# Feed-forward as a per-tile pipeline with early weights, and row-group value products in the wide attention

### What does this kernel compute?

```python
def _L0_ffn_ref(x, w1, b1, gamma, beta, w2, b2):      # F = 2048
    def activation_quant(x):
        scale = 127.0 / jnp.clip(jnp.max(jnp.abs(x), axis=-1, keepdims=True), EPS, None)
        return jnp.clip(jnp.round(x * scale), -128.0, 127.0) / scale
    def bitlinear(x, w, b):                            # weights ternary, one scale each
        return jnp.einsum('bsd,fd->bsf', activation_quant(x), weight_quant(w)) + b
    h = bitlinear(x, w1, b1)
    h = jax.nn.gelu(h, approximate=False)
    h = layernorm(h, gamma, beta)
    return bitlinear(h, w2, b2)

def _L1_attn_ref(hidden_states, w_q, w_k, w_v, w_o):   # 16 heads of 128, 4 key/value heads
    ...
    scores = jnp.einsum('bhqd,bhkd->bhqk', q, k) / jnp.sqrt(jnp.asarray(HD, dt))
    probs = jax.nn.softmax(scores + bias, axis=-1)
    out = jnp.einsum('bhqk,bhkd->bhqd', probs, v)
...
x = x + _L0_attn_ref(_layernorm(x, axis=-1), ...)
x = x + _L0_ffn_ref(_layernorm(x, axis=-1), ...)
x = x + _L1_xattn_ref(_layernorm(x, axis=-1), ...)
x = x + _L1_attn_ref(_layernorm(x, axis=-1), ...)
```

### What does the change do?

The first feed-forward gets its own function, `feed_forward_normed`. Its w1, gamma, beta and b1 are loaded in the block of the attention in front of it, into a part of BIG that the attention's raw weights have left. b1 comes in as three rows of a matmul (high and low part, against rows of 1/scale), so no engine adds it. Gelu reads PSUM and sums its row on the way; a Square pass gives the variance; the inverse root is a power on GpSimd; the norm is folded into one scale per row of `(h - mu) * gamma + beta * sigma`. A ring of three tiles replaces the whole hidden array.

In the wide attention the score of each head lands on its own 32 partitions, so the turned probabilities need one copy and no zeroed array; each value product contracts over the 32 rows of one batch, and the outputs of the four batches lie in four banks.

```diff
-                sm = softmax_parts("wa", stack, float(1.0 / np.sqrt(np.float32(HD1))), 2, False, True)
-                PV_BANKS = (4, 5, 6, 7)
+                sm = softmax_parts("wa", stack, float(1.0 / np.sqrt(np.float32(HD1))), 2, False, False)
+                PV_BANK = 4
...
-                                last = pe.matmul(PS[:, SCORE_BANK[t % 2], at:at + S], qT[:, g, b, :],
-                                                 kT[:, g, b * S:(b + 1) * S], start=True, stop=True)
+                                for h in range(GH):
+                                    lo = h * S
+                                    last = pe.matmul(PS[lo:lo + S, SCORE_BANK[t % 2], at:at + S],
+                                                     qT[:, g, b, lo:lo + S], kT[:, g, b * S:(b + 1) * S],
+                                                     start=True, stop=True)
...
-                            last = pe.matmul(
-                                PS[:, PV_BANKS[g], :], v[:, t, g * P:(g + 1) * P],
-                                sm["probsT"][:, t % 2, g * GH:(g + 1) * GH, :].rearrange("p h q -> p (h q)"),
-                                start=True, stop=True)
+                            cols = slice(g * P, (g + 1) * P)
+                            for b in range(BPT):
+                                rows = slice(b * S, (b + 1) * S)
+                                last = pe.matmul(PS[:, PV_BANK + b, cols], v[rows, t, cols],
+                                                 sm["probsT"][rows, t % 2, cols], start=True, stop=True)
...
-                    steps((2, score), (0, value), (1, lambda t: sm["turn"](pe, t)))
+                    steps((0, value), (1, lambda t: sm["turn"](pe, t)), (3, score))
...
+            def copy_turned(act, t):
+                act.wait_ge(turn_done, t + 1)
+                if t >= 2:
+                    act.wait_ge(pv_done, t - 1)
+                act.activation(probsT[:, t % 2, :], PS[:, TURN_BANK[t % 2], :], ACT.Copy).then_inc(spread_a, 1)
...
-                    steps((2, lambda t: sm["exp"](act, t)), (0, copy), (1, lambda t: sm["spread_scalar"](act, t)))
+                            act.activation(oT[:, g, t, :].rearrange("p (h b q) -> p b h q", h=GH, b=BPT),
+                                           PS[:, PV_BANK:PV_BANK + BPT, g * P:(g + 1) * P].rearrange(
+                                               "p b (h q) -> p b h q", h=GH), ACT.Copy).then_inc(o_copied, 1)
+                    steps((0, copy), (1, lambda t: sm["copy_turned"](act, t)), (2, lambda t: sm["exp"](act, t)))
...
-                    steps((1, lambda t: sm["after_exp"](dve, t)), (2, lambda t: sm["before_exp"](dve, t)),
-                          (1, lambda t: sm["spread_vector"](dve, t)))
+                    steps((1, lambda t: sm["after_exp"](dve, t)), (2, lambda t: sm["before_exp"](dve, t)))
```

More of the change, by code:

```diff
@@ L1049, in build, with softmax_parts @@
         SCORE_BANK, TURN_BANK = (0, 1), (2, 3)
-        def softmax_parts(name, stack, scale, mask, multiply, shared):
+        def softmax_parts(name, stack, scale, mask, multiply, spreads):
             comp = sb(name + "_comp", [P, 3, G * P], stack=stack)
@@ L1057, in softmax_parts @@
             sinv = sb(name + "_inv", [P, 3, 16], stack=stack)
-            probsT = sb(name + "_probsT", [P, 2, H, P], stack=stack)
+            probsT = sb(name + "_probsT", [P, 2, H, P] if spreads else [P, 2, G * P], stack=stack)
             clear_done = sem(name + "_clear")
@@ L1066, in softmax_parts @@
             turn_done = sem(name + "_turn")
-            spread_a, spread_v = sem(name + "_spread_a"), sem(name + "_spread_v")
+            spread_a = sem(name + "_spread_a")
             pv_done = sem(name + "_pv")
@@ L1119, in turn @@
                     pe.wait_ge(spread_a, t - 1)
-                    if shared:
-                        pe.wait_ge(spread_v, t - 1)
                 for g in range(G):
@@ L1142, in spread_scalar @@
                 before_spread(act, t)
-                spread(t, (0, 1) if shared else range(BPT), lambda o, i: act.activation(o, i, ACT.Copy)
+                spread(t, range(BPT), lambda o, i: act.activation(o, i, ACT.Copy)
                        ).then_inc(spread_a, 1)
-            def spread_vector(dve, t):
-                before_spread(dve, t)
-                spread(t, (2, 3), dve.tensor_copy).then_inc(spread_v, 1)
+            def copy_turned(act, t):
[3 more added lines that the diff above has]
+                act.activation(probsT[:, t % 2, :], PS[:, TURN_BANK[t % 2], :], ACT.Copy).then_inc(spread_a, 1)
             def values_ready(pe, t):
                 pe.wait_ge(spread_a, t + 1)
-                if shared:
-                    pe.wait_ge(spread_v, t + 1)
             return dict(clear=clear, begin=begin, before_exp=before_exp, exp=exp, after_exp=after_exp, turn=turn,
-                        spread_scalar=spread_scalar, spread_vector=spread_vector, values_ready=values_ready,
+                        spread_scalar=spread_scalar, copy_turned=copy_turned, values_ready=values_ready,
                         probsT=probsT, score_done=score_done, comp_done=comp_done, pv_done=pv_done)
@@ L1165, in steps, with early_inputs, load, clear @@
                         part(n + ahead)
+        BR = 96
+        def early_inputs(name, first):
+            stack = ExitStack()
+            F_AT = 3 * F
+            w1 = BIG[:, F_AT:F_AT + DC * F // 2].bitcast(BF16)
+            F_AT += DC * F // 2
+            gamma = BIG[:, F_AT:F_AT + F]
+            beta = BIG[:, F_AT + F:F_AT + 2 * F]
+            braw = BIG[0:BR, F_AT + 2 * F:F_AT + 3 * F]
+            brow = sb(name + "_brow", [BR, F], F32R, stack=stack, side="right")
+            w1_in, b_in, brow_in = sem(name + "_w1_in"), sem(name + "_b_in"), sem(name + "_brow_in")
+            cleared = sem(name + "_brow_clear")
+            brow_high, brow_done = sem(name + "_brow_high"), sem(name + "_brow_done")
+            def load(sp):
+                sp.wait_ge(cleared, 1)
+                for r in range(0, BR, 32):
+                    sp.dma_start(braw[r:r + 1, :], dram["b1"][0:1, :]).then_inc(brow_in, 16)
+                sp.dma_start(w1.rearrange("p (n k) -> p n k", n=FP), ternary[first].rearrange("n p k -> p n k")
+                             ).then_inc(w1_in, 16)
+                sp.dma_start(gamma, dram["gamma"]).then_inc(b_in, 16)
+                sp.dma_start(beta, dram["beta"]).then_inc(b_in, 16)
+            def clear(pool):
+                pool.memset(braw, 0.0).then_inc(cleared, 1)
+            def high(act):
+                act.wait_ge(brow_in, 48)
+                act.activation(brow[:, :], braw, ACT.Copy).then_inc(brow_high, 1)
+            def low(pool):
+                pool.wait_ge(brow_high, 1)
+                pool.tensor_tensor(brow[32:33, :], braw[32:33, :], brow[32:33, :], ALU.subtract
+                                   ).then_inc(brow_done, 1)
+            return dict(stack=stack, w1=w1.rearrange("p (c f) -> p c f", c=DC), gamma=gamma, beta=beta, brow=brow,
+                        w1_in=w1_in, b_in=b_in, brow_done=brow_done, load=load, clear=clear, high=high, low=low)
         def narrow_projections(name, use, cross, q, kT, v, bo, bias_done):
@@ L1177, in narrow_projections @@
                 if cross:
-                    raw = sb(name + "_wq", [P, DC, D], stack=stack)
+                    raw = BIG[:, DC * TOK:DC * (TOK + D)].rearrange("p (c n) -> p c n", c=DC)
                     wkv = sb(name + "_wkv", [P, 2 * D], stack=stack)
@@ L1181, in narrow_projections @@
                 else:
-                    raw = sb(name + "_wqkv", [P, DC, 3 * D], stack=stack)
+                    raw = BIG[:, DC * TOK:DC * (TOK + 3 * D)].rearrange("p (c n) -> p c n", c=DC)
                     wv = sb(name + "_wv", [P, DC, D], F32R, stack=stack)
@@ L1343, in _, with narrow_attend @@
                                               ).then_inc(v_copied, 1)
-        def narrow_attend(name, scale, mask, multiply, cross, q, kT, v, bias_done):
+        def narrow_attend(name, scale, mask, multiply, cross, q, kT, v, bias_done, early):
             stack = ExitStack()
@@ L1358, in narrow_attend @@
                 out_done, added = sem(name + "_out"), sem(name + "_added")
-                sm = softmax_parts(name, stack, scale, mask, multiply, False)
+                sm = softmax_parts(name, stack, scale, mask, multiply, True)
                 PV_BANK, OUT_BANK = (4, 5), (6, 7)
@@ L1365, in _ @@
                     sp.dma_start(wo_raw[:, :, :], dram["wo1x" if cross else "wo0a"]).then_inc(o_in, 16)
+                    if early:
+                        early["load"](sp)
                 @block.gpsimd
                 def _(pool):
+                    if early:
+                        early["clear"](pool)
                     sm["clear"](pool)
+                    if early:
+                        early["low"](pool)
                 @block.tensor
@@ L1427, in exp @@
                         sm["exp"](act, t)
```

(63 more changed lines are left out.)

259 lines of the change are left out of this document (added).

### Where does the old version spend its time?

The page is one execution under the profiler, slowest core; times in us unless marked ns, Lnnn a source line. Parts: engine busy times, 40 slices in busy tenths (PEclk is TensorE's granted clock), DMA queues, the critical chain, the costliest instruction groups (busy, mean ns, idle before and its releaser), DMA issues. The chain is left out here.

```text
span 1398.2 us, 20160 instructions
## 1 busy us (share of the span) xinstructions
PE 1182.4 (85%) x7810; PEld 871.5 (62%) x7810; DVE 931.3 (67%) x1535; ACT 675.8 (48%) x1182; POOL 421.4 (30%) x340
## 2 busy tenths in 40 slices
PE   4999999599999997987571166977699999799799
PEld 3566666388885885866430144656588887488555
DVE  5877777399995654338679996266575535566566
ACT  2556565488885442215365342434365514644273
POOL 0656565587770002010064770010055510000000
PEclk9999999799999997998886578979899988899899
DMA  4333341223324442000220001000111010145301
GB/s 164 127 117 128 113 131 59 56 73 95 103 61 136 151 150 106 0 32 3 105 114 0 0 1 54 7 33 3 61 46 53 23 46 1 51 174 211 121 8 53
DMA packets 64062, 103.88 MB, mean 74 GB/s; under 512 B 22400, under 2 KB 43232, under 8 KB 58848
## 3 DMA queue, kind: packets, MB, share of 16 engines
q1 hardware_dynamic: 63968, 102.59, 22.1%
HBM read 92.07 MB, written 10.50 MB: 73 GB/s over the span
## 5 line engine op out<-in xcount | busy, mean ns | idle before, releaser
L583 POOL TENSOR_TENSOR roped<-roped,turned 128x512 f32<-128x512 f32 x96 | 125.9, 1325 | 98.0 <-DVE turned L549 98.0
L1795 PE MATMUL PS<-ident,BIG 128*128 128x128 f32 x256 | 37.8, 311 | 73.4 <-DVE BIG L241 72.2
L256 PE MATMUL PS<-ident,HN 128*128 128x128 f32 x192 | 39.7, 353 | 53.1 <-DVE HN L201 32.6
L1795 PEld LDWEIGHTS PS<-ident,BIG 128*128 128x128 f32 x256 | 34.2, 162 | 78.7 <-issue 55.9
L549 DVE TENSOR_TENSOR roped<-PS,rope_q_sb 128x512 f32<-128x512 f32 x96 | 65.6, 684 | 16.6 <-ACT turned L489 12.6
L256 PEld LDWEIGHTS PS<-ident,HN 128*128 128x128 f32 x192 | 30.0, 182 | 67.9 <-DVE HN L201 25.0
L1873 ACT ACTIVATE f_hq<-PS,negm 128x512 bf16<-128x512 f32 x64 | 39.9, 690 | 66.8 <-PE PS L1795 66.8
L1782 PE MATMUL PS<-f_w,f_xq 128*128 128x512 bf16 x256 | 63.4, 405 | 8.4 <-ACT f_xq L267 8.4
L819 DVE TENSOR_REDUCE nmax<-PS 128x1 f32<-128x257 f32 x128 | 54.4, 425 | 20.1 <-PE PS L719 19.1
L1883 POOL TENSOR_TENSOR BIG<-BIG,f_b 128x2048 f32<-128x2048 f32 x8 | 37.9, 4774 | 89.6 <-DMA f_beta<-in_beta 89.6
L719 PE MATMUL PS<-kT,BIG 128*128 128x257 f32 x256 | 62.4, 387 | 2.8 <-ACT kT L783 2.8
(11 more groups left out here) (276 smaller groups left out, 3520.9 us busy)
## 6 DMA issues: line engine op xcount, KB each, us to landing
raw<-in_ffw SPq DMA_DIRECT2D x16, 1024.0 KB, 4.8
xo_raw<-in_ffw SPq DMA_DIRECT2D x8, 1024.0 KB, 5.7
f_w<-ternary SPq DMA_DIRECT2D x4, 2048.0 KB, 10.3
wa_out_raw<-in_ffw SPq DMA_DIRECT2D x8, 1024.0 KB, 6.5
wa_raw<-in_wqk SPq DMA_DIRECT2D x20, 256.0 KB, 2.6
wq_raw<-in_wq SPq DMA_DIRECT2D x16, 256.0 KB, 2.6
kv<-in_ctx SPq DMA_DIRECT2D x32, 128.0 KB, 2.7
kt<-in_ctx SPq DMA_DIRECT2D x64, 64.0 KB, 2.5
```

The source lines that it names most:

```text
L256: last = pe.transpose(PS[:, banks[t % 2], c * P:(c + 1) * P], HN[:, t % 2, c * P:(c + 1) * P], ident[:, :])
L583: added = pool.tensor_tensor(roped[:, h % 2, m, cols], roped[:, h % 2, m, cols], turned[:, m, cols], ALU.add)
L1795: last = pe.transpose(PS[:, f, c * P:(c + 1) * P], hid[:, t, k * P:(k + 1) * P], ident[:, :])
```

### What were the times without the change?

| what | us |
|---|---|
| median of 3 executions | 1400.55 |
| the profiled execution's own time | 1400.11 |
| its span | 1398.2 |
| PE busy (share) | 1182.4 (85%) |
| DVE busy | 931.3 (67%) |
| ACT busy | 675.8 (48%) |
| POOL busy | 421.4 (30%) |
| mean granted TensorE clock | 0.917 |

### Did it help?

Change in run time: -6.3%.

The changed kernel takes 1311.16 us (median of 4 executions, 1308.58 to 1312.47), against 1398.7 us for the kernel before in the same session: a ratio of 0.937, 95% interval 0.9342 to 0.9399.

What follows compares the result with a forecast made beforehand. Both changed stages lie wholly on the path; interlocked VectorE and TensorE pace the feed-forward, VectorE's loop and ScalarE's passes the wide attention. Gains of 44 and 22 us give 1400.5 - 66 = 1334 us, range 1312 to 1362.

Steps and rivals of the forecast that it cites:

- head, to VectorE's first tile: Feed-forward, ahead of its eight tiles: about 25 us for norm, scales, turning and the first product up.
- its eight tiles: Feed-forward's steady part: eight tiles at 12.5 us each, 100 us.
- its end: Feed-forward, behind the eight tiles: 9 us for quantising, turning and multiplying down the last tile.
- gain of the feed-forward: Whole feed-forward: 134 us in place of 178, 44 less.
- gain of the wide attention: Wide attention: 5.7 us a tile in place of 8.5, 22 us less in all, if four row groups overlap.
- The pace of a tile: Feed-forward: VectorE's 11.9 us and TensorE's about 12 interlock, so 12.5 us a tile.
- VectorE's three passes: Feed-forward, each tile: three VectorE passes over 2048 columns at 2.29 us each, beside 5 us for its other steps.
- TensorE's 11.1 us a tile: Feed-forward: TensorE needs 88.9 / 8 = 11.1 us a tile, about 12 with four bias matmuls.
- GpSimd's passes of 4.8 us go away: Feed-forward: GpSimd's 4.8 us passes over a tile vanish; its power works on one column.
- VectorE's three scale groups in the head set the start: Feed-forward's head: VectorE's three scale groups, not the early loads, decide the start; no separate size given.
- The early loads matter little by themselves: Loads made ahead of the feed-forward: little effect by themselves, no size given.
- The way to a slower kernel that the forecast named: Wide attention stays 68 us without value-product overlap; feed-forward's unhidden chain takes 19 us a tile: 1409 us; slower 0.03.

### Why was the prediction right in kind and too small in size?

The forecast was 1334 us with a range of 1312 to 1362; the kernel takes 1311.2. **The main cause of the measured gain** is the feed-forward, 179.1 to 115.9 us, 63.2 of 87.7. It became a pipeline in which VectorE, almost without a gap, takes a tile every 10.4 us while the other engines work on the tiles beside it. Two things make that possible, and both were tested. With the overlap of tiles taken out and every instruction kept, a tile took 19.2 us on average and the feed-forward 178.3, all of the gain there lost. With one unneeded GpSimd pass of 4.5 us put into each tile, a tile took 14.5 us and the kernel 1342.0. The second part is the wide attention, 76.4 to 48.1 us, where TensorE's score products fell from 3.66 to 1.30 us a tile and its value products from 3.68 to 1.17. When the value products were put on one row group (the same 32 of TensorE's 128 rows for all of them, so that they cannot overlap), the block took 88.5 us and the kernel 1350.5, though at a lower clock. No run took back the scores' part.

Step by step, predicted against measured:

| term, us | predicted | measured |
|---|---|---|
| feed-forward: head, to VectorE's first tile | 25 | 19.9 (694.00 to 713.93) |
| its eight tiles | 100 (12.5 each) | 82.8 (713.93 to 796.69) |
| its end | 9 | 13.2 (to 809.88) |
| gain of the feed-forward | 44 | 63.2 |
| gain of the wide attention | 22 | 28.3 |
| attention in front | 0 | -5.3 |
| all the rest | 0 | 1.6 |

- **The pace of a tile was the term that failed: 12.5 us taken, 10.4 measured, 17 us over eight tiles.** It was put together from 11.9 us on VectorE, about 12 on TensorE and a surcharge because the two interlock. VectorE's three passes were sized right (6.9 us taken; 2.35, 2.35 and 2.29 measured); the rest of its tile is 3.4 us and not 5, most one-column steps taking 0.15 to 0.21.
- TensorE's 11.1 us a tile were its busy time before divided by eight, at granted clocks of 0.81, 0.50 and 0.80. In a full tile of the new pipeline the clock is 1.00, and TensorE is busy for 10.0 us with the four new bias matmuls included, not 12. Nor is there a surcharge: with the bias matmuls left out TensorE was busy for 9.2 us of a tile, and the tile stayed at 10.43.
- The head and the end were off by about as much in opposite directions, so that luck kept them out of the sum. The 9 us for quantising, turning and multiplying down the last tile were close (8.4 us, 796.69 to 805.04); the last residual add, its statistics and the start of the next block, another 4.8 us, had been left out.
- The forecast said that GpSimd's passes of 4.8 us go away, and nothing of what they had cost VectorE. VectorE was busy for 155.4 us of the feed-forward before and for 98.9 after, in part because it has fewer passes to make. But part of the 155.4 was standing still: one normalising pass of 128x512, 0.55 us elsewhere, lasted 4.74 us beside GpSimd's add of b1 (first row below). A run with one more GpSimd pass in each tile shows the same on a one-column product, 4.25 us in place of 0.16. The Trainium skill ("SBUF — State Buffer", section "Who interferes with whom") says that a VectorE instruction with two inputs in SBUF contends with a GpSimd instruction that reads SBUF, and that the order of issue decides which of the two blocks. The 4.25 us agree: GpSimd's pass had begun 0.28 us earlier, and the product ended with it. Two inputs are not needed, though: the normalising pass reads a single tile. The residual add, which has one of its inputs in PSUM, kept its 0.75 us beside a GpSimd pass (last two rows). All three rows are from before the change:

```profile
710.88 4.74 DVE L201 TENSOR_SCALAR HN<-X,meanvar,rstd 128x512 f32<-128x512 f32 x1 [1.42 <-PE PS L256]
...
829.12 5.14 POOL L1886 TENSOR_TENSOR BIG<-BIG,f_gamma 128x2048 f32<-128x2048 f32 x1 [5.38 <-ACT BIG L1858]
830.56 0.75 DVE L1899 SCALAR_TENSOR_TENSOR X<-PS,f_deq,X 128x512 f32<-128x512 f32 x1 [0.70 <-PE PS L1805]
```

- That VectorE's three scale groups in the head set the start was right: it goes from the last of them to the first tile without a wait. Even there GpSimd takes its share. VectorE's four scalings of 128x512 took 4.76 us while GpSimd added b2 to three tiles (4.10 us); in a run that loaded w1, gamma and beta only in the feed-forward's own block, where those adds came afterwards, they took 1.67.
- The early loads matter little by themselves: right, and now measured. With w1, gamma and beta loaded in the feed-forward's own block the time was 1311.3 us. But "little" hid a cost: the attention in front grew by 5.3 us, one trace against one. In it GpSimd's subtraction on a single partition, 4.54 us, stretches VectorE's normalising step from 0.69 to 5.00 us; without the subtraction the step is 0.69 again and the attention 3.1 us shorter, which is near the spread of that stage from run to run.
- The wide attention: the mechanism was right, that TensorE falls below 5 us a tile (1.17, 0.66 and 1.30 measured for value products, turning and scores) and VectorE's loop takes over. The forecast of about 46 us was close to the 48.1 measured, and the starts of VectorE's tiles lie 4.4 to 5.3 us apart, as its loop of about 5 us said. It named products on four row groups alone, while the scores, now on four groups of output partitions, gave as much. What was mis-sized was the time before: 68 us were read from a window that ended at 1206, while the block ran to 1214.6 and took 76.4.
- The value products on four row groups take 1.17 us a tile at a granted clock of 1.00 and 2.09 at 0.50; on one row group they take 7.19 us at 0.50, 3.4 times the 2.09. The Trainium skill ("TensorE: Matmul & The Clock Gate", section "Measured speedup vs the span model") gives 3.07 times for four row groups, with products of 512 columns; the factor here, with 128 columns, is near it.
- The way to a slower kernel that the forecast named, value products that do not overlap and a tile chain of 19 us, was the right one to fear: with either of the two brought about by an edit, the stage lost its whole gain (88.5 us, at the lower clock, and 178.3 us). It did not happen because four row groups do overlap and the order of issue keeps two to three tiles in work.

### What carries over to other kernels?

Size a pipeline by the engine that is full, and read the durations of the others at the clock that they will have in the steady state: here a TensorE time from stretches with waits, at a low clock, overstated what it needed in a stretch without. Count a GpSimd pass over SBUF tensors as VectorE time as well when VectorE has element-wise steps beside it that read only SBUF, even when nobody waits for the result; reductions (2.29 us beside a pass and alone) and steps that read PSUM kept their length here. Before taking a stage's time from a window, check with the next block's first instruction that the window reaches its end.

### What did the runs show that was not expected?

- A TensorE that the profile shows busy without a gap does not by itself get the high clock. With the value products on one row group it was busy for 50.00 of 50 us in the middle of the block (1090 to 1140), and the granted clock was 0.50 all through; in the changed kernel the block had it busy for 29.79 of 48 us at 0.82.
- A GpSimd instruction on one partition holds up VectorE as long as one on all 128: 1x2048 took 4.54 us and stretched a VectorE step to 5.00; 128x2048 took 4.51 us and stretched one to 4.25.
- A stage that no edit touches varies by up to 3.5 us from run to run: the attention in front took 75.0 to 78.5 us in five profiles of the same code for it. Differences of that size are not read from one trace.
